# Turning router rows with TensorE transpositions and VectorE additions, in place of float32 products with a matrix of ones

## Chip, cores and metric

One core of a Trainium2 chip runs the kernel. The time is the device time of one execution in microseconds (us), the median over several runs. The kernel is one launch with no work on the host in between.

## The reference

The input x has 8 samples of 128 tokens and 512 features, in float32. Two layers are added to it in turn. The first is a gated feed-forward network with low-rank adapters chosen by sample (width 1376), followed by an int8 layer of 512 to 512. The second is what this change is in, two mixtures of eight rank-16 adapters, one behind the other:

```python
def _L1_cond_ref(x, language_ids, W, Wr, A, B):
    base = jnp.einsum('btd,od->bto', x, W)
    logits = jnp.einsum('btd,ed->bte', x, Wr) + bias[:, None, :]   # 5.0 at the sample's language
    topw, topi = jax.lax.top_k(logits, 2)
    weights = jax.nn.softmax(topw, axis=-1)
    ...
    return base + 2.0 * lora_out

def _L1_ffn_ref(x, W_base, b_base, W_router, A, B):
    base = xf @ W_base.T + b_base
    logits = xf @ W_router.T                  # xf: output of the first
    rw, sel = jax.lax.top_k(logits, 2)
    ...
    return (base + lora).reshape(bs, seq, -1)

x = x + _L1_ffn_ref(_L1_cond_ref(x, ...), ...)
```

## The kernel before, in words

Features lie on the partitions, tokens on the free axis: x is `XF`, four tiles of 128 features by two halves of 512 tokens (a half is 4 samples). Large products are made from float32r operands, each split in a high and a low part, so `product` issues three matmuls: high by high (L1044), high weights by low data (L1045), low weights by high data (L1046). `high` (L362, ScalarE) and `rest` (L675, VectorE) make the parts. All orders are written by hand: each engine has one program, and semaphores join them.

The second layer runs from about 230 us on. First TensorE multiplies weights of the two mixtures with each other (L1286, L1287), so that both routers can be applied to the same x: the second router's logits are a part linear in x, and a part from the first mixture's gated hidden values `gh` by a small matrix `RB`. `RT` holds for each of the 4 feature tiles 32 columns: 8 of the first router high, 8 of the second high, 8 of the second low, 8 of the first low. `route(h)` (L1294, matmuls at L1298 and L1299) gives `ROUTE`, 32 rows by 512 tokens for a half, and ScalarE copies it to SBUF as `route_t` (`copy_route`, L632).

The choice of experts needs tokens on the partitions. `logits_1(h)` (L1310) turns 128 tokens at a time: `route_t`'s slice, 32 rows by 128 tokens, is the loaded operand, and the moving one is `sum_parts`, a 32x16 matrix of zeros and ones from the constants. Column e adds row e and its low-part row, so that 16 finished columns per sample come out, in bank `LOGITS`. `second_of(h)` (L1323, matmul at L1329) later adds `gh` by `RB` to the second eight of them, in the same columns.

TensorE's order around it: `route(0)`, `hidden_1(0)`, `logits_1(0)`, `route(1)`, `hidden_1(1)`, `logits_1(1)`, `hidden_2(0)`, `last_main(0, 0)`, `spread(0)`, `last_main(0, 1)`, `spread(1)`, `second_of(0)`, `hidden_2(1)`, `last_main(0, 2)`, `second_of(1)`, `last_main(0, 3)`, four `last_first`, `spread(2)`, two of `last_main` and `last_first` for half 1, four `last_second`, `spread(3)`, and the rest of half 1. `last_main`, `last_first` and `last_second` make the output in banks. A large product here has 512 moving columns; `hidden_2` and `last_main` have twelve each, `last_first` and `last_second` three each. `spread(n)` (L1332) waits for the gates of choice n and lays them on the adapters' rows for `gated`.

VectorE's order: `choose(0)`, `choose(1)`, `gated(0)`, `gated(1)`, `choose(2)`, `choose(3)`, `gated(2)`, two output tiles, `gated(3)`, the other output tiles. `choose(n)` (L970) is a router (0 and 1: the first, of half 0 and 1; 2 and 3: the second). It waits for `logits_done`, moves the logits from PSUM to `logit` (L977 adds the language bias, L979 copies) and signals `logits_read`; then it takes the eight largest and their indices, the gap of the two first (ScalarE takes the exponential, `exp_gap`, L640), and some ten short steps to the gates, each chained with `link` (the next waits until the one before has written), up to the last `GSL` at L1004 with `gates_done`. `gated(n)` (L1008) multiplies hidden values by the spread gates.

TensorE waits for `logits_read` in `logits_1(1)` and in `second_of`, and for the gates in `spread`. The constants `cst` come in one transfer issued on POOL's queue (L345), behind the wait for the first half of x.

Of the kernel before, what the change touches and what calls it, by code (L numbers as in the profile page):

```python
# [10 lines left out]
ALU = mybir.AluOpType  # L11
ACT = mybir.ActivationFunctionType

P = 128
# [4 lines left out]
HS = B // HALVES  # L19
# [5 lines left out]
E = 8  # L25
# [15 lines left out]
RC = 4 * E  # L41
# [3 lines left out]
C_BIAS = C_IOTA + E  # L45
C_OWN = C_BIAS + 2 * KD
C_ID = C_OWN + HS * NB
C_SEL = C_ID + 2 * E
CONSTS = C_SEL + P
WARMUP = 14  # L50
SCRATCH = 2048
# [21 lines left out]
def build(nc, x, ids, consts, a_gu, a_dn, b_gu, b_dn, w_gu, w_dn, q_w, q_scale, routers, l1_s, l1_v, out):  # L73
    with ExitStack() as ctx:
# [3 lines left out]
        def at(name, kb, shape, dt=F32):  # L78
            return nc.alloc_sbuf_tensor_at(name, shape, dt, offset=int(kb * KB))

        def ring(name, kb, n, shape, dt, step):
            return [at(f"{name}{i}", kb + i * step, shape, dt) for i in range(n)]


        cst = at("cst", 2.5, [P, CONSTS])
        SEL = at("SEL", 3.5, [P, P], F32R)
        lang_bias = at("lang_bias", 4, [P, B, E])
# [2 lines left out]
        lang_i = at("lang_i", 4.53125, [P, B], I32)  # L90
        lang_f = at("lang_f", 4.5625, [P, B])
        warm = at("warm", 4.59375, [P, 1])
        logit = at("logit", 4.75, [P, HS, E])
        top8 = at("top8", 4.875, [P, HS, E])
        top8_i = at("top8_i", 5, [P, HS, E], U32)
# [11 lines left out]
        RB = at("RB", 6.28125, [P, E])  # L107
# [62 lines left out]
        gh = ring("gh", 180.5, 2, [P, TOK], F32, 2)  # L170
        GHH = ring("GHH", 184.5, 4, [P, TOK], F32R, 2)
        GHL = ring("GHL", 192.5, 4, [P, TOK], F32R, 2)
        route_t = at("route_t", 200.5, [RC, TOK])
# [1 line left out]
        pair_mask = cst[:, C_PAIR:C_PAIR + HS]  # L175
        down_mask = cst[:, C_DOWN:C_DOWN + HS]
        own_block = cst[:, C_OWN:C_OWN + HS * NB]
        sum_parts = cst[0:RC, C_ID:C_ID + 2 * E]
        iota_e = cst[:, C_IOTA:C_IOTA + E]

        PB = [ctx.enter_context(nc.psum_tensor(f"bank{i}", [P, TOK], F32)) for i in range(8)]
# [2 lines left out]
        ROUTE, GATET, LOGITS = PB[6], PB[5], PB[4]  # L184
# [4 lines left out]
        def sems(*names):  # L189
            return [sem(n) for n in names]  # L190
# [20 lines left out]
        route_done, route_copied, logits_done, logits_read, gap_done, exp_done, gates_done = sems(  # L211
            "route_done", "route_copied", "logits_done", "logits_read", "gap_done", "exp_done", "gates_done")
# [6 lines left out]
        def f32(ap):  # L219
            return ap.bitcast(F32)  # L220
# [5 lines left out]
        def rt(k, n=RC, first=0):  # L226
            return RT[:, k * P + first:k * P + first + n]
# [438 lines left out]
        def _(dve):  # L666
            count = [0]

            def link(ins):
                count[0] += 1  # L670
                ins.then_inc(chain, 1)
                dve.wait_ge(chain, count[0])

            def rest(dst, src, hi):
                return nc.vector.tensor_tensor(dst, src, f32(hi), ALU.subtract)  # L675
# [159 lines left out]
            for c in range(PLAIN, FC):  # L835
# [30 lines left out]
                if c == 5:  # L866
                    nc.vector.tensor_copy(SEL[:, :], cst[:, C_SEL:C_SEL + P]).then_inc(sel_ready, 1)
                if c == 7:
                    dve.wait_ge(bd_hi, 3)
                    rest(BD2[64:128, :, :], bd_raw[:, :, :], BD1[0:64, :, :]).then_inc(bd_lo, 1)  # L870
                if c == 8:
                    dve.wait_ge(rt_hi, 1)
                    for k in range(KD):
                        last = rest(rt(k, E, 3 * E), rt_raw[:, k, :], rt(k, E))
# [59 lines left out]
            for n in range(FC + 4, ITEMS):  # L934
                split_wd(n)
                split_act1(n)
                j = n - FC - 4
# [32 lines left out]
            def choose(n):  # L970
                i, h = divmod(n, 2)
                dve.wait_ge(logits_done, n + 1)
                if n:
                    dve.wait_ge(logits_read, n)
                route = LOGITS[:, h * HS * 2 * E:(h + 1) * HS * 2 * E].rearrange("p (j c) -> p j c", c=2 * E)
                if i == 0:
                    nc.vector.tensor_tensor(logit[:, :, :], route[:, :, 0:E], lang_bias[:, h * HS:(h + 1) * HS, :], ALU.add).then_inc(logits_read, 1)  # L977
                else:
                    nc.vector.tensor_copy(logit[:, :, :], route[:, :, E:2 * E]).then_inc(logits_read, 1)  # L979
                dve.wait_ge(logits_read, n + 1)  # L980
                for j in range(HS):
                    last = nc.vector.max(top8[:, j, :], logit[:, j, :])
                link(last)
                nc.vector.tensor_tensor(gap[:, :, :], top8[:, :, 1:2], top8[:, :, 0:1], ALU.subtract).then_inc(gap_done, 1)
                for j in range(HS):
                    last = nc.vector.max_index(top8_i[:, j, :], top8[:, j, :], logit[:, j, :])
                link(last)
                link(nc.vector.tensor_copy(top2_f[:, :, :], top8_i[:, :, 0:2]))
                nc.vector.tensor_tensor(onehot[:, :, :, :], cst[:, C_IOTA:C_IOTA + E].unsqueeze(1).unsqueeze(1).to_broadcast([P, HS, 2, E]),
                                        top2_f[:, :, :].unsqueeze(3).to_broadcast([P, HS, 2, E]), ALU.is_equal)  # L990

                dve.wait_ge(exp_done, n + 1)
                link(nc.vector.tensor_scalar(half_sum[:, :, :], gap_e[:, :, :], 0.5, 0.5, ALU.mult, ALU.add))
                link(nc.vector.reciprocal(gate2[:, :, 0:1], half_sum[:, :, :]))
                link(nc.vector.tensor_tensor(gate2[:, :, 1:2], gate2[:, :, 0:1], gap_e[:, :, :], ALU.mult))
                link(nc.vector.tensor_tensor(chosen[:, :, :, :], onehot[:, :, :, :], gate2[:, :, :].unsqueeze(3).to_broadcast([P, HS, 2, E]), ALU.mult))
                link(nc.vector.tensor_tensor(gates[:, :, :], chosen[:, :, 0, :], chosen[:, :, 1, :], ALU.add))
                link(nc.vector.transpose(gates_t[:, :], gates[:, :, :].rearrange("p j e -> p (j e)")))
                link(nc.vector.tensor_copy(GTH[:, :], gates_t[:, :]))
                link(rest(GTL[:, :], gates_t[:, :], GTH[:, :]))  # L1000
                if n >= 2:
                    dve.wait_ge(gatet_done, n - 1)
                for wide, narrow in ((GSH[h], GTH), (GSL[h], GTL)):
                    last = nc.vector.tensor_tensor(wide[:, :, :], f32(narrow[:, :]).unsqueeze(1).to_broadcast([P, HS * NB, BLK]),  # L1004
                                                   own_block.unsqueeze(2).to_broadcast([P, HS * NB, BLK]), ALU.mult)
                last.then_inc(gates_done, 1)
# [16 lines left out]
            for m in range(ZT):  # L1023
                split_z(m)
            choose(0)
            choose(1)
            gated(0)
            gated(1)
            choose(2)
            choose(3)  # L1030
            gated(2)
# [10 lines left out]
        def _(pe):  # L1042
            def product(bank, wh, wl, mh, ml, start, stop=False):
                nc.tensor.matmul(bank, wh, mh, start=start, stop=False, skip_group_check=True)  # L1044
                nc.tensor.matmul(bank, wh, ml, start=False, stop=False, skip_group_check=True)  # L1045
                return nc.tensor.matmul(bank, wl, mh, start=False, stop=stop, skip_group_check=True)  # L1046
# [226 lines left out]
            for m in range(ZT):  # L1273
# [5 lines left out]
                for k in range(KD):  # L1279
# [5 lines left out]
                    for w, v, first, final in ((sh, vh, k == 0, False), (sh, vl, False, False), (sl, vh, False, k == KD - 1)):  # L1285
                        nc.tensor.matmul(one[:, 0:CUT], w, v[:, 0:CUT], start=first, stop=final, skip_group_check=True)  # L1286
                        last = nc.tensor.matmul(two[:, 0:ZN - CUT], w, v[:, CUT:ZN], start=first, stop=final, skip_group_check=True)  # L1287
# [22 lines left out]
            def logits_1(h):  # L1310
                pe.wait_ge(route_copied, h + 1)
                if h:
                    pe.wait_ge(logits_read, h)
                for j in range(HS):
                    c = 2 * E * (h * HS + j)
                    last = nc.tensor.matmul(LOGITS[:, c:c + 2 * E], route_t[:, j * P:(j + 1) * P], sum_parts, start=(h == 0 and j == 0), stop=False, skip_group_check=True)  # L1316
                last.then_inc(logits_done, 1)

            def hidden_2(h):
# [3 lines left out]
            def second_of(h):  # L1323
                pe.wait_ge(gh_lo, h + 1)
                product(HID[2 + h][:, :], ZH[:, KD, D:SN], ZL[:, KD, D:SN], GHH[h][:, :], GHL[h][:, :], False, True).then_inc(hid_done, 1)
                pe.wait_ge(logits_read, h + 2)
                for j in range(HS):
                    c = 2 * E * (h * HS + j) + E
                    last = nc.tensor.matmul(LOGITS[:, c:c + E], gh[h][:, j * P:(j + 1) * P], RB[:, :], start=False, stop=True, skip_group_check=True)  # L1329
                last.then_inc(logits_done, 1)  # L1330

            def spread(n):  # L1332
# [67 lines left out]
def _const_table(np):  # L1400

    t = np.zeros((P, CONSTS), np.float32)
    row = np.arange(P)[:, None]
    sample = np.arange(HS)[None, :]
    t[:, C_PAIR:C_PAIR + HS] = (row % PAIR // RANK == sample % 2) * LORA_SCALE
    t[:, C_DOWN:C_DOWN + HS] = (row % (HS * RANK) // RANK == sample) * LORA_SCALE
    t[:, C_IOTA:C_IOTA + E] = np.arange(E)

    t[:, C_OWN:C_OWN + HS * NB] = row % BLK // E * NB + row // BLK == np.arange(HS * NB)[None, :]
    part = np.concatenate([np.eye(2 * E), np.eye(2 * E)[np.r_[E:2 * E, 0:E]]])  # L1410
    t[0:RC, C_ID:C_ID + 2 * E] = part
    t[:, C_SEL:C_SEL + P] = row % E == np.arange(P)[None, :] // RANK
    return t

# [59 lines left out]
```

## Time and profile before

| | us |
|---|---|
| median of 3 runs | 306.2 |
| lowest, highest | 306.15, 306.92 |
| profiled execution, its own time | 306.3 |
| its span, first to last instruction | 304.5 |

Over the span TensorE's matmuls are busy for 299.2 us, its weight loads for 248.1, VectorE for 189.7, ScalarE for 138.8, POOL for 8.5. The granted TensorE clock is 1.00 of full speed.

How to read it: matmuls are pipelined, so the busy time of TensorE counts records that overlap, and the time that one costs is the distance from its start to the next one's. PE is TensorE's matmul, PEld its weight load, DVE VectorE, ACT ScalarE, SP the queue of most transfers. What stands in brackets behind a row is the idle time of the engine before it and what ended it.

### The profile page before, as it was taken

What the parts mean: (1) busy time and instruction counts of PE and PEld (TensorE: products, weight loads), DVE (VectorE), ACT (ScalarE), POOL (GpSimd) and SP (SyncE); (2) the same over time, 40 slices, a digit from 0 to 9 for tenths busy, and PEclk for the clock granted to TensorE, in tenths of its full rate; (3) what the DMA queues carried; (4) which work ended last, traced back from release to release, by engine and by line L of the source; (5) the groups of instructions that cost most, each with busy time, mean ns of one, the idle gap of its engine ahead of it and who ended that gap; (6) DMA issues with size and microseconds to landing.
All of it is one profiled execution on the core that took longest, in us unless ns stands there. A gap on an engine that the chain in (4) does not pass through costs nothing.

```text
span 304.5 us, 4213 instructions
## 1 busy us (share of the span) xinstructions
PE 299.2 (98%) x1408; PEld 248.1 (81%) x1408; DVE 189.7 (62%) x382; ACT 138.8 (46%) x250; POOL 8.5 (3%) x21
## 2 busy tenths in 40 slices
PE   8999999999999999999999999999999999999995
PEld 6798887888888888888888878788889977888884
DVE  1599899736658575866546568756745226666162
ACT  4579957515465655555463644744404224011000
POOL 0400000000000000000000000000000000000000
PEclk9999999999999999999999999999999999999999
DMA  5826532423130404031024647200000000000033
GB/s 170 285 76 177 179 96 73 129 71 105 35 122 19 127 11 134 17 110 36 17 52 165 232 174 305 77 0 2 0 0 3 0 0 2 0 0 2 0 139 138
DMA packets 13575, 24.96 MB, mean 82 GB/s; under 512 B 2994, under 2 KB 6466, under 8 KB 13170
## 3 DMA queue, kind: packets, MB, share of 16 engines
q1 hardware_dynamic: 12722, 22.37, 22.3%
q0 software_dynamic: 832, 2.33, 3.0%
q8 instruction: 11, 0.18, 0.3%
q14 instruction: 10, 0.08, 0.1%
HBM read 21.41 MB, written 2.10 MB: 77 GB/s over the span
## 4 chain that ended last, share of the span: by engine, by line
PE 84%; DVE 5%; DMA 4%; ACT 3%; issue 2%; SPq 0%; ACTq 0%
PE bank L1044 22%; PE bank L1045 22%; PE bank L1046 22%; PE bank L1286 4%; PE bank L1064 3%; PE bank L1287 2%; DMA wd_raw<-in_w_dn 2%; DMA XF<-in_x 2%; PE bank L1116 1%; PE bank L1117 1%; DVE act L750 1%; PE bank L1316 1%; PE bank L1298 1%; PE bank L1059 1%; PE bank L1058 1%
## 5 line engine op out<-in xcount | busy, mean ns | idle before, releaser
L1044 PE MATMUL bank<-PH,WSH 128*128 128x512 f32 x88 | 34.7, 394 | 0.3 <-ACT bank L362 0.2
L1045 PE MATMUL bank<-PL,WSH 128*128 128x512 f32 x88 | 34.5, 392 | 0.0
L1046 PE MATMUL bank<-PH,WSL 128*128 128x512 f32 x88 | 34.3, 389 | 0.0
L1044 PE MATMUL bank<-TXH,WSH 128*128 128x512 f32 x64 | 25.0, 391 | 0.0
L1045 PE MATMUL bank<-TXL,WSH 128*128 128x512 f32 x64 | 25.0, 390 | 0.0
L1046 PE MATMUL bank<-TXH,WSL 128*128 128x512 f32 x64 | 24.9, 389 | 0.0
L1044 PEld LDWEIGHTS bank<-PH,WSH 128*128 128x128 f32 x88 | 16.6, 188 | 3.9 <-ACT bank L362 0.6
L1046 PEld LDWEIGHTS bank<-PH,WSL 128*128 128x128 f32 x88 | 16.5, 188 | 3.6
L1045 PEld LDWEIGHTS bank<-PL,WSH 128*128 128x128 f32 x88 | 16.6, 189 | 2.7
L425 ACT ACTIVATE sil<-bank 128x512 f32<-128x512 f32 x22 | 12.8, 594 | 12.1 <-PE bank L1064 12.1
L362 ACT ACTIVATE A0H<-act 128x512 fp32r<-128x512 f32 x11 | 6.9, 630 | 22.5 <-DVE act L759 21.0
L1045 PE MATMUL bank<-A0L,WDH 128*128 128x512 f32 x44 | 17.2, 390 | 0.0
L1046 PE MATMUL bank<-A0H,WDL 128*128 128x512 f32 x44 | 17.2, 390 | 0.0
L1044 PE MATMUL bank<-A0H,WDH 128*128 128x512 f32 x44 | 17.1, 389 | 0.0
L362 ACT ACTIVATE PH<-XF 128x512 fp32r<-128x512 f32 x16 | 9.3, 624 | 16.8 <-PE bank L1046 11.6
L675 DVE TENSOR_TENSOR WSL<-w_sum,WSH 128x1024 fp32r<-128x1024 f32 (+2 forms) x10 | 11.2, 1118 | 8.6 <-ACT WSH L362 8.5
L1044 PE MATMUL bank<-PH,ZH 128*128 128x512 f32 x40 | 15.9, 398 | 0.0
L1064 PEld LDWEIGHTS bank<-RGU,BGU 96*128 96x128 f32 x88 | 14.1, 190 | 2.1
L362 ACT ACTIVATE snap<-bank 128x512 f32<-128x512 f32 x16 | 9.6, 598 | 13.3 <-PE bank L1046 13.3
L1046 PE MATMUL bank<-PH,ZL 128*128 128x512 f32 x40 | 15.6, 390 | 0.0
L1045 PE MATMUL bank<-PL,ZH 128*128 128x512 f32 x40 | 15.6, 390 | 0.0
L1064 PE MATMUL bank<-RGU,BGU 96*128 96x256 f32 x88 | 14.8, 283 | 0.0
(204 smaller groups left out, 718.4 us busy)
## 6 DMA issues: line engine op xcount, KB each, us to landing
wd_raw<-in_w_dn SPq DMA_DIRECT2D x22, 256.0 KB, 2.9
w_raw<-in_w_gu SPq DMA_DIRECT2D x9, 512.0 KB, 3.5
out_t<-XF SPq DMA_DIRECT2D x8, 256.0 KB, 2.1
v_raw<-in_l_v SPq DMA_DIRECT2D x1, 1792.0 KB, 8.4
s_raw<-in_l_s SPq DMA_DIRECT2D x1, 1536.0 KB, 6.2
b_raw<-in_b_gu SPq DMA_DIRECT2D x88, 16.0 KB, 1.7
BGU<-BGU POOLq DMA_DIRECT2D x9, 128.0 KB, 2.2
XF<-in_x SPq DMA_DIRECT2D x4, 256.0 KB, 5.4
```

The source lines that it names most:

```text
L362: return nc.scalar.activation(dst, src, ACT.Copy)
L425: nc.scalar.activation(sil[h][:, :], gate[:, :], ACT.Silu).then_inc(sil_done[h], 1)
L675: return nc.vector.tensor_tensor(dst, src, f32(hi), ALU.subtract)
L750: nc.vector.tensor_tensor(dst, sil[h][:, :], PB[PLAIN_BANKS[c, h][1]][:, :], ALU.mult).then_inc(act_done[h], 1)
L1044: nc.tensor.matmul(bank, wh, mh, start=start, stop=False, skip_group_check=True)
L1045: nc.tensor.matmul(bank, wh, ml, start=False, stop=False, skip_group_check=True)
L1046: return nc.tensor.matmul(bank, wl, mh, start=False, stop=stop, skip_group_check=True)
L1058: nc.tensor.matmul(TGU[h][:, cols], both, PH[:, k, toks], start=(k == 0), stop=(k == KD - 1), skip_group_check=True)
L1059: last = nc.tensor.matmul(TGU[h][0:2 * PAIR, cols], both[:, 0:2 * PAIR], PL[:, k, toks], start=False, stop=(k == KD - 1), skip_group_check ...
L1064: last = nc.tensor.matmul(bank[:, p * QT:(p + 1) * QT], BGU[c % 2][:, 2 * h + p, g * P:(g + 1) * P], RGU[:, h, 2 * g + p, :], start=False, ...
L1286: nc.tensor.matmul(one[:, 0:CUT], w, v[:, 0:CUT], start=first, stop=final, skip_group_check=True)
L1287: last = nc.tensor.matmul(two[:, 0:ZN - CUT], w, v[:, CUT:ZN], start=first, stop=final, skip_group_check=True)
```

## The change

`logits_1` transposes the slices of `route_t` with a 32x32 identity from the constants, so that all 32 rows come out as 32 columns per sample, parts not added. `second_of` writes its product to columns of its own, started anew, in place of accumulating. `choose` adds the parts on VectorE: for the first router high with bias, then low (two instructions where there was one); for the second a copy of the high part, then the low part, then the product of `second_of` (three where there was one), with a `link` between them. There are two new small tiles for the sums in between. The identity makes the constants 16 columns longer.

```diff
-C_SEL = C_ID + 2 * E
+C_SEL = C_ID + RC
...
+        part_l = at("part_l", 4.625, [P, HS, E])
+        part_m = at("part_m", 6.3125, [P, HS, E])
...
-        sum_parts = cst[0:RC, C_ID:C_ID + 2 * E]
+        ident = cst[0:RC, C_ID:C_ID + RC]
...
-                route = LOGITS[:, h * HS * 2 * E:(h + 1) * HS * 2 * E].rearrange("p (j c) -> p j c", c=2 * E)
+                route = LOGITS[:, h * HS * RC:(h + 1) * HS * RC].rearrange("p (j c) -> p j c", c=RC)
                 if i == 0:
-                    nc.vector.tensor_tensor(logit[:, :, :], route[:, :, 0:E], lang_bias[:, h * HS:(h + 1) * HS, :], ALU.add).then_inc(logits_read, 1)
-                else:
-                    nc.vector.tensor_copy(logit[:, :, :], route[:, :, E:2 * E]).then_inc(logits_read, 1)
+                    link(nc.vector.tensor_tensor(part_l[:, :, :], route[:, :, 0:E], lang_bias[:, h * HS:(h + 1) * HS, :], ALU.add))
+                    nc.vector.tensor_tensor(logit[:, :, :], part_l[:, :, :], route[:, :, 3 * E:RC], ALU.add).then_inc(logits_read, 1)
+                else:
+                    c = 2 * HS * RC + h * HS * E
+                    link(nc.vector.tensor_copy(part_l[:, :, :], route[:, :, E:2 * E]))
+                    link(nc.vector.tensor_tensor(part_m[:, :, :], part_l[:, :, :], route[:, :, 2 * E:3 * E], ALU.add))
+                    nc.vector.tensor_tensor(logit[:, :, :], part_m[:, :, :], LOGITS[:, c:c + HS * E].rearrange("p (j c) -> p j c", c=E), ALU.add).then_inc(logits_read, 1)
...
-                    c = 2 * E * (h * HS + j)
-                    last = nc.tensor.matmul(LOGITS[:, c:c + 2 * E], route_t[:, j * P:(j + 1) * P], sum_parts, start=(h == 0 and j == 0), stop=False, skip_group_check=True)
+                    c = RC * (h * HS + j)
+                    last = nc.tensor.transpose(LOGITS[:, c:c + RC], route_t[:, j * P:(j + 1) * P], ident)
...
-                    c = 2 * E * (h * HS + j) + E
-                    last = nc.tensor.matmul(LOGITS[:, c:c + E], gh[h][:, j * P:(j + 1) * P], RB[:, :], start=False, stop=True, skip_group_check=True)
+                    c = 2 * HS * RC + E * (h * HS + j)
+                    last = nc.tensor.matmul(LOGITS[:, c:c + E], gh[h][:, j * P:(j + 1) * P], RB[:, :], start=True, stop=True, skip_group_check=True)
...
-    part = np.concatenate([np.eye(2 * E), np.eye(2 * E)[np.r_[E:2 * E, 0:E]]])
-    t[0:RC, C_ID:C_ID + 2 * E] = part
+    t[0:RC, C_ID:C_ID + RC] = np.eye(RC)
```

## Rows read from the trace of the kernel before

**Rows 1.** The page: busy time by engine; the chain that ended last, by engine.
```profile
PE 299.2 (98%) x1408; PEld 248.1 (81%) x1408; DVE 189.7 (62%) x382; ACT 138.8 (46%) x250; POOL 8.5 (3%) x21
...
PE 84%; DVE 5%; DMA 4%; ACT 3%; issue 2%; SPq 0%; ACTq 0%
```

**Rows 2.** Waits of TensorE, whole run, longest first: us, times, longest.
```profile
PE bank L1150 <- POOL idle L342: 1.3, 1, 1.3
PE bank L1159 <- DVE PL L675: 0.2, 1, 0.2
```

**Rows 3.** Busy time in two windows, with the granted clock (PEclk, behind POOL).
```profile
250.73:252.04 1.31, 1.31 (x11) 0.96 (x9) 0.00 (x0) 0.87 (x2) 0.00 (x0) 1.00 0.00 0
256.44:257.75 1.31, 1.31 (x11) 0.97 (x9) 0.52 (x1) 0.60 (x1) 0.00 (x0) 1.00 0.00 0
```

**Rows 4.** The line L1316: durations in ns, smallest, median, largest.
```profile
L1316 PEld LDWEIGHTS bank<-cst,route_t x16: 181/187/187, 251.0 to 257.5; 32*128 32x128 f32 x16
L1316 PE MATMUL bank<-cst,route_t x16: 257/258/278, 251.0 to 257.6; 32*128 32x16 f32 x16
```

**Rows 5.** Timeline of TensorE around the first `logits_1`: start, duration, instruction.
```profile
250.50 0.39 PE L1045 MATMUL bank<-PL,SWH 128*128 128x512 f32 x1
250.73 0.39 PE L1046 MATMUL bank<-PH,SWL 128*128 128x512 f32 x1
...
251.05 0.96 PEld L1316 LDWEIGHTS bank<-cst,route_t 32*128 32x128 f32 x8 [0.35 <-issue]
...
251.82 0.19 PEld L1316 LDWEIGHTS bank<-cst,route_t 32*128 32x128 f32 x1
...
252.04 0.11 PEld L1298 LDWEIGHTS bank<-PH,RT 128*32 128x32 f32 x1
```

**Rows 6.** Timeline of TensorE around the products of the first `second_of`.
```profile
267.40 1.08 PEld L1329 LDWEIGHTS bank<-RB,gh 128*128 128x128 f32 x8
...
268.29 0.19 PEld L1329 LDWEIGHTS bank<-RB,gh 128*128 128x128 f32 x1
...
268.43 0.49 PE L1044 MATMUL bank<-PH,ZH 128*128 128x512 f32 x1
```

**Rows 7.** Timeline of VectorE, the start of `choose(0)`.
```profile
252.15 0.19 DVE L977 TENSOR_TENSOR logit<-bank,lang_bias 128x32 f32<-128x32 f32 x1 [3.82 <-PE bank L1316]
...
252.37 0.37 DVE L982 MAX8 top<-logit 128x8 f32<-128x8 f32 x4
```

**Rows 8.** Timeline of VectorE, the start of `choose(2)`.
```profile
269.65 0.18 DVE L979 COPY logit<-bank 128x32 f32<-128x32 f32 x1
```

**Rows 9.** Gates written (L1004), `spread` loads (L1336), `gated` (L1013): lines, then timeline.
```profile
L1004 DVE TENSOR_TENSOR GSL<-GTL,cst x4: 683/684/685, 256.3 to 279.8; 128x512 fp32r<-128x512 f32 x4
...
L1336 PEld LDWEIGHTS bank<-GSH,SEL x4: 187/188/188, 263.1 to 290.8; 128*128 128x128 f32 x4
...
261.98 0.69 DVE L1004 TENSOR_TENSOR GSL<-GTL,cst 128x512 fp32r<-128x512 f32 x1
...
263.97 0.69 DVE L1013 TENSOR_TENSOR gh<-hid,bank 128x512 f32<-128x512 f32 x1 [1.30 <-PE bank L1337]
...
266.27 0.19 PEld L1336 LDWEIGHTS bank<-GSH,SEL 128*128 128x128 f32 x1
...
273.78 0.69 DVE L1004 TENSOR_TENSOR GSL<-GTL,cst 128x512 fp32r<-128x512 f32 x1
...
280.87 0.19 PEld L1336 LDWEIGHTS bank<-GSH,SEL 128*128 128x128 f32 x1
...
281.74 0.69 DVE L1013 TENSOR_TENSOR gh<-hid,bank 128x512 f32<-128x512 f32 x1 [1.24 <-PE bank L1337]
```

**Rows 10.** The constants: transfer, its issue, and the first line that reads them.
```profile
cst<-in_consts POOLq DMA_DIRECT2D x1, 92.0 KB, 2.4
...
L345 POOL DMA_DIRECT2D cst<-in_consts x1: 682/682/682, 9.5 to 9.5; - x1
...
L718 DVE TENSOR_TENSOR TM<-TB,cst x2: 683/684/684, 21.7 to 25.9; 64x512 f32<-64x512 f32 x2
```

## The prediction

> **What bounds the kernel now.** I read the page first. TensorE is busy for 98% of the span, VectorE for 62%, and the chain that ended last is TensorE's for 84% [rows 1]. Then the waits of TensorE over the whole run: apart from 1.3 us ahead of its warm-up products none is longer than 0.2 us, and those lie far from this change [rows 2]. So TensorE's order of work is the time: whatever leaves its queue here shortens the run, unless a wait opens, and work added to VectorE costs nothing so long as its result is early. The granted clock is 1.00 in the stretch of the change, the level of 2.4 GHz [rows 3].
>
> **Part 1: what leaves TensorE.** `logits_1` has four float32 products for each half, eight in all. The row of the line counts sixteen weight loads and sixteen matmuls [rows 4]: each product is run twice, on a load of 128 columns each time, and a matmul of only 16 columns. Next I look at starts. The last large product ahead starts at 250.73, the eight loads start between 251.05 and 251.82, and the next line's first load at 252.04 [rows 5]. So the 1.31 us are an entry of 0.32, seven steps of 0.77 / 7 = 0.110 us, and an exit of 0.22. The second half shows the same 1.31 (256.44 to 257.75), with the same count of loads [rows 3]. The step is set by the load: the other float32 products, with 8 moving columns instead of 16 but again 128 columns loaded, have a mean near it as well, (268.29 - 267.40) / 7 = 0.13 with their entry inside [rows 6], while the 32-column weights of the router load in 0.11 us instead of 0.19 [rows 5].
>
> A transposition only moves bits through, so I take it to run once: one load of the same 128 columns, one matmul of 32 columns. That leaves four steps less in each half, 2 x 4 x 0.110 = **0.88 us**. Entry and exit I keep: they are there at a change from 128 rows to 32 and back, and transpositions load 32 rows too. That the moving side grows from 16 to 32 columns I cost at nothing; a 512-column product takes a step of 0.23 us (250.50 to 250.73) [rows 5], so 16 columns more are some 0.01 us, and they lie under the next load.
>
> No row shows a transposition on TensorE, so its step is bounded. Below: 0.110, the load's own pace. I look for nothing shorter, as the same columns are loaded. If the transpositions also did without the slow entry and exit, the stretches would lose more: 0.32 instead of 0.23 and 0.22 instead of 0.11, twice, is 0.40 us on top, a gain of 1.28. Above: 0.22, the step from the last load of this line to the next line's first load, the nearest row in which a load isn't taken ahead of the matmul before it [rows 5]. Then four single passes last as long as eight double ones, and the gain is nothing. I take 0.110, since all these loads of the same operand have it, in both halves.
>
> By the rows a small matmul's record lasts 0.258 us though one starts every 0.110 [rows 4, 5]: the duration is not the step. The Trainium skill, page "TensorE: Matmul & The Clock Gate", section "Part 4: PE-mode transpose", has a transposition at about 275 ns inside a kernel, which speaks against this change: taken as a step, eight would be 2.2 us, at 306.6. No run here has shown one yet; I read that figure as a duration like the 0.258, which is why it doesn't enter the sum. The same page, section "Terms", calls the transposition mode four times faster for float32, which sides with one pass.
>
> **Part 2: what comes to VectorE.** The first router's logits take one more addition in `choose(0)` and `choose(1)`, the second's two more in `choose(2)` and `choose(3)`. Each has the shape of the addition that is there, 128x32 from PSUM: 0.19 us, and with the chained wait behind it 0.22 (252.15 to 252.37) [rows 7]. Six of them are 1.3 us of VectorE. Ahead of whom? Behind them in VectorE's queue come the choice, the gates and then `gated`, and TensorE waits for the gates in `spread`:
> - gates of `choose(0)`: written at 256.3 + 0.68 = 257.0, their `spread` loads at 263.1. Slack 6.1 us.
> - gates of `choose(1)`: 261.98 + 0.69 = 262.67 against 266.27. Slack 3.6, to which 0.22 is added and no more, because `choose(1)` itself starts when TensorE gives it the transpositions: both shift together.
> - gates of `choose(2)`: 274.47 against 280.87, slack 6.4; of `choose(3)`: 280.5 against 290.8, slack 10.3 [rows 9].
>
> `gated(0)` and `gated(2)` were released by `spread` after VectorE had been idle for 1.30 and 1.24 us [rows 9], so the 0.22 or 0.44 in front of them disappear there. TensorE also waits for `logits_read`. The first reading is over at 252.34 [rows 7], and needed when the second half's stretch begins, after 256.44 [rows 3]. The third is over at 269.83 [rows 8], and needed behind the 24 large products of `hidden_2(1)` and `last_main(0, 2)`, over 5 us after `second_of(0)`. Additions in front leave some 4 us. ScalarE's `exp_gap` moves with the choice. Cost on the path: 0. If that cover were gone, two halves would expose 0.22 to 0.44 each.
>
> **Part 3: what moves without a price.** The second router's products get columns of their own and start them anew: the same eight double passes. The identity makes the constants' transfer, 92 KB now with 2.4 us to landing [rows 10], 8 KB longer (16 more floats in 128 rows). It is issued once, behind the first half of x on POOL's queue, with four transfers of x and one of the ids behind it; VectorE reads the constants first at 21.7 us, and the issue is at 9.5 [rows 10], so some 0.2 us more go unseen. Everything behind the change, tail and stores included, hangs on TensorE and shifts with it.
>
> **Sum.** The profiled execution took 306.3 us, a span of 304.5 and 1.8 around it. Less 0.88 is 305.4. The median of the runs shown is 306.2, 0.1 below it (306.15 to 306.92), so the forecast against it is **305.3 us**. 0.3% of 306.2 is 0.92 us, about what a measurement of this kernel can tell from no change; my gain is 0.29%, a hair inside. That decides between "faster" and "same" less by the mechanism than by a tenth of a microsecond.
>
> **Rivals.**
> - *More than the passes goes*: the loads of transpositions, or of what follows them, are taken ahead, and entry and exit shrink. Gain 1.28, 304.9 us. For it: behind a float32 product the next line is slow even when all 128 rows are used (the large product at 268.43 lasts 0.49 us instead of 0.39) [rows 5, 6], so part of the exit belongs to float32 products rather than to 32 rows. Against it: the entry is late only with 32 rows. Chance 15%.
> - *The step is the record*: each transposition starts when the matmul record ahead ends, every 0.258 us. Eight are 2.06 where sixteen steps are 1.76: 0.3 us slower, 306.5 us, inside what can't be told from no change. For it: no row shows the mode's step. Against it: records of 0.258 start every 0.110 in this line [rows 4, 5]. This is where the Trainium skill's 275 ns, page "TensorE: Matmul & The Clock Gate", would lead. Chance 8%.
> - *Nothing is gained*: a transposition's load isn't overlapped with the matmul ahead (step 0.22), or it is run in two passes after all, and the change doesn't do what it says. 306.2. For it: no row shows the mode. Against: the eight loads of this line overlap freely. Chance 12%, ends between included.
> - *Slower*: in `logits_1` each transposition runs alone, its load and then its matmul, 0.187 + 0.258 = 0.45 us by the line's rows [rows 4]. Eight are 3.56 where sixteen steps are 1.76: 1.8 us slower, 308.0 us. It decides from a step of 0.22 us upwards, and is measurable (0.92 us) from 0.34. Against it: nothing else in this kernel runs so. Chance 8%.
> - *VectorE becomes the bound*: it would have to be over 3.6 us late ahead of the second `spread`; the change adds 0.22. Chance 1%.
>
> My forecast has the other 56%. Around it, runs differ by about 0.1 us, so near half of its chance falls past 0.92. Faster: 0.26 of the forecast and 0.15 of the first rival, 0.41. Slower by over 0.3%: 0.08. Same: 0.51. The range reaches from the first rival (304.9, less 0.1 of scatter: 304.8) past the case of no gain (306.2) to that of the record as a step (306.5), and leaves out the serial case.
>
> **What the changed profile would show.** The line of the transpositions with 8 loads and 8 matmuls instead of 16 and 16; from the last large product's start to the next line's, 0.87 us in place of 1.31; the loads 0.11 apart. Two more additions in each second choice, 0.2 us each, with the `spread` products without idle time ahead and `gated(0)` still released by them. TensorE's list of waits without a new entry. I am wrong if the line still has 16 loads, if its loads lie 0.2 us or more apart, if entry or exit differ by over 0.1 us, or if TensorE waits for the gates or `logits_read`.

## The result, and the profile after

| | before | changed |
|---|---|---|
| median, us (6 runs each) | 306.21 | 304.66 |
| lowest, highest | 306.02, 306.92 | 304.05, 305.00 |
| ratio, 95% interval | | 0.9945, 0.9931 to 0.9959 |
| profiled execution: span | 304.5 | 302.9 |

The change is faster by 1.55 us, 0.5% (0.4 to 0.7% by the interval). The forecast was 0.88 us, 305.3, in a range of 304.8 to 306.5: the direction and the place are right, the size isn't, and the time lies 0.14 us under the range.

The line of the transpositions in the changed kernel (its durations in ns: smallest, median, largest), which answers to [rows 4]:

```profile
L1322 PEld LDWEIGHTS bank<-cst,route_t x8: 133/136/137, 250.7 to 256.0; 32*128 32x128 f32 x8
L1322 PE MATMUL bank<-cst,route_t x8: 220/222/243, 250.7 to 256.0; 32*128 32x32 f32 x8
```

There are 8 loads and 8 matmuls where there were 16 and 16, as forecast. But the load has also become shorter, 136 ns in place of 187, for the same 128 columns. Its timeline and the two stretches, from the last large product's start to the next line's first instruction, answer to [rows 5] and [rows 3]:

```profile
250.40 0.39 PE L1052 MATMUL bank<-PH,SWL 128*128 128x512 f32 x1
...
250.71 0.32 PEld L1322 LDWEIGHTS bank<-cst,route_t 32*128 32x128 f32 x4 [0.35 <-issue]
...
250.90 0.14 PEld L1322 LDWEIGHTS bank<-cst,route_t 32*128 32x128 f32 x1
...
251.07 0.11 PEld L1304 LDWEIGHTS bank<-PH,RT 128*32 128x32 f32 x1
...
251.33 0.39 PE L1305 MATMUL bank<-PL,RT 128*16 128x512 f32 x1
```

```profile
250.40:251.07 0.67, 0.67 (x6) 0.32 (x4) 0.00 (x0) 0.25 (x1) 0.00 (x0) 1.00 0.00 0
255.47:256.15 0.68, 0.68 (x7) 0.32 (x5) 0.68 (x2) 0.26 (x1) 0.00 (x0) 1.00 0.00 0
```

Read it as before: an entry of 0.31 us, three steps of (250.90 - 250.71) / 3 = 0.063, an exit of 0.17. Together 0.67 where the forecast had 0.87 and the kernel before 1.31. The first stretch is 0.64 us shorter, the second 0.63, both together 1.27. The granted clock, behind the idle POOL, is 1.00 in both.

VectorE's additions and what stands behind them answer to [rows 7 to 9]:

```profile
251.18 0.19 DVE L979 TENSOR_TENSOR part_l<-bank,lang_bias 128x32 f32<-128x32 f32 x1 [3.19 <-PE bank L1322]
...
251.41 0.19 DVE L980 TENSOR_TENSOR logit<-part_l,bank 128x32 f32<-128x32 f32 x1
...
260.61 0.69 DVE L1010 TENSOR_TENSOR GSL<-GTL,cst 128x512 fp32r<-128x512 f32 x1
262.39 0.69 DVE L1019 TENSOR_TENSOR gh<-hid,bank 128x512 f32<-128x512 f32 x1 [1.09 <-PE bank L1343]
263.85 0.69 DVE L677 TENSOR_TENSOR GHL<-gh,GHH 128x512 fp32r<-128x512 f32 x1 [0.77 <-ACT GHH L364]
...
268.07 0.18 DVE L983 COPY part_l<-bank 128x32 f32<-128x32 f32 x1
268.29 0.19 DVE L984 TENSOR_TENSOR part_m<-part_l,bank 128x32 f32<-128x32 f32 x1
268.51 0.19 DVE L985 TENSOR_TENSOR logit<-part_m,bank 128x32 f32<-128x32 f32 x1
```

One step of VectorE is 0.22 to 0.23 us as forecast, and `gated(0)` is still released by TensorE's `spread`, after 1.09 us of idle time where there were 1.30. TensorE's waits have no new entry (the second was there before too, on L1044), and the 0.2 us on L1159 of [rows 2] is gone:

```profile
PE bank L1156 <- POOL idle L344: 1.3, 1, 1.3
PE bank L1050 <- ACT bank L364: 0.2, 1, 0.2
```

The stretches explain 1.27 of the 1.6 us between the two spans. Laid side by side by start, the two executions' matmuls lie apart in the first 15 us, which evens out to 0.06 us; the rest shows at one place, still ahead of the changed code. In the profile of the kernel before TensorE waited there:

```profile
194.22 0.39 PE L1046 MATMUL bank<-A1Hb,WDL 128*128 128x512 f32 x1
194.76 0.47 PE L1116 MATMUL bank<-A1H,ADN 128*128 128x512 f32 x1 [0.15 <-DVE A1L L675]
195.07 0.40 PE L1117 MATMUL bank<-A1L,ADN 128*64 128x512 f32 x1
```

and in the changed kernel it didn't:

```profile
194.28 0.39 PE L1052 MATMUL bank<-A1Hb,WDL 128*128 128x512 f32 x1
194.51 0.39 PE L1122 MATMUL bank<-A1H,ADN 128*128 128x512 f32 x1
194.74 0.40 PE L1123 MATMUL bank<-A1L,ADN 128*64 128x512 f32 x1
```

The kernel before came into this place 0.06 us earlier and left it 0.33 later. Whether that belongs to the change, and whether 0.063 is the step of a transposition, the experiments ask.

### The profile page after: what moved, and what is told of

Its sections match the earlier page's. It is cut to its first block, busy times and chain, and to the rows that moved or that the text cites. A ratio compares the mean times of both kernels' runs of the same rounds, so it can differ in the third digit from the quotient of the medians.

```text
span 302.9 us, 4203 instructions
## 1 busy us (share of the span) xinstructions
PE 298.0 (98%) x1400; PEld 247.5 (82%) x1400; DVE 190.9 (63%) x388; ACT 138.9 (46%) x250; POOL 8.6 (3%) x21
## 4 chain that ended last, share of the span: by engine, by line
PE 93%; DVE 3%; ACT 2%; issue 1%; POOL 0%; ACTq 0%; POOLq 0%
PE bank L1050 24%; PE bank L1051 24%; PE bank L1052 24%; PE bank L1292 4%; PE bank L1070 3%; PE bank L1293 2%; PE bank L1156 2%; PE bank L1123 2%; PE bank L1122 2%; DVE act L752 1%; PE bank L1304 1%; PE bank L1065 1%; PE bank L1064 1%; PE bank L1305 1%; PE bank L1163 1%
```

## Experiments

**The kernel before, once more.** No edit.

> The kernel before, unchanged, once more. The changed kernel was 1.55 us faster by the medians, but its two stretches of transpositions show 0.64 us less each, 1.28 together; the other 0.33 us lie at 194.5 us, where TensorE waited in the profile of before (a weight tile behind a large transfer) and not in that of after. Theory A (the wait is chance, it comes and goes between executions of one kernel): ratio 1.000, and this profile may have the wait or not. Rival B (the wait belongs to the kernel before, and the change removed it): the wait of 0.2 to 0.3 us is there at 194.5 us again. If this profile is without it, span near 304.2, B falls.

Ratio 1.0001 (0.9992 to 1.0011). Its waits of TensorE:

```profile
PE bank L1150 <- POOL idle L342: 1.3, 1, 1.3
PE bank L1044 <- DVE act L750: 0.4, 1, 0.4
PE bank L1044 <- ACT bank L362: 0.2, 1, 0.2
```

The wait at 194.5 us isn't there, nor in full in any later profile; the changed kernel with 64 rows, below, has 0.2 us of it. Another of 0.4 us is here, at 35 us, which neither of the first two profiles has, and with it the span is 304.4. So such waits come and go between executions of one kernel, and rival B falls: the 0.33 us between the two first profiles are no part of the change.

**A product with the identity.**

```diff
-  last = nc.tensor.transpose(LOGITS[:, c:c + RC], route_t[:, j * P:(j + 1) * P], ident)
+  last = nc.tensor.matmul(LOGITS[:, c:c + RC], route_t[:, j * P:(j + 1) * P], ident, start=True, stop=True, ...)
```

> The changed kernel with one edit: the identity is applied by an ordinary float32 product instead of a transposition; VectorE's six additions stay. Theory A (all of the gain is the transposition's: half the passes, and 0.063 instead of 0.110 us for each): 16 loads and 16 matmuls again, each stretch 1.31 us, time 306.2, or 305.9 without the chance wait at 194.5. Rival B (something else in the change gains, the constants or the order of transfers): stretches at 1.31 but a time of 304.9 to 305.3.

305.87 us, ratio 1.0005 (0.9996 to 1.0014): the whole gain is gone. The line is back at the old counts and the old load, with 32 moving columns in place of 16:

```profile
L1322 PEld LDWEIGHTS bank<-cst,route_t x16: 181/187/187, 250.7 to 257.2; 32*128 32x128 f32 x16
L1322 PE MATMUL bank<-cst,route_t x16: 271/271/292, 250.7 to 257.3; 32*128 32x32 f32 x16
```

Its first stretch goes from 250.42 to 251.74, 1.32 us. So neither the constants nor VectorE's part gains anything, and 16 moving columns more cost 0.01 us. It also has VectorE's six additions without their reward, and is not slower than before.

**Each transposition twice.**

```diff
+  for _ in range(2):
       last = nc.tensor.transpose(LOGITS[:, c:c + RC], route_t[:, j * P:(j + 1) * P], ident)
```

> The changed kernel with each transposition issued twice, 16 in all, the same result written over itself. Theory A (a transposition costs a step of 0.063 us, entry and exit are paid once for each stretch): each stretch 0.67 + 4 x 0.063 = 0.92 us, 0.5 us slower than the changed kernel (305.2). Rival B (the step is the load's 0.110 as I forecast, and the short stretch comes from entry and exit): 4 x 0.110 more, 0.88 us slower (305.5).

305.18 us, ratio 0.998 (0.997 to 0.999), against 304.5 to 304.7 for the changed kernel: 0.5 to 0.65 us more, between the 0.5 of theory A and the 0.88 of rival B. The trace decides. The stretch is 0.93 us, where theory A had 0.92 and rival B 1.11:

```profile
250.77:251.70 0.93, 0.93 (x11) 0.57 (x9) 0.00 (x0) 0.50 (x1) 0.00 (x0) 1.00 0.00 0
```

**64 rows in place of 32.**

```diff
-  route_t: [32, 512], ident: 32x32, output 32 columns
+  route_t: [64, 512], ident: 64x64, output 64 columns
```

> The changed kernel with the transposed operand widened from 32 to 64 rows (rows 32 to 63 are what lies in memory; their 32 columns are written over by the next transposition or product, so the result is the same). Theory A (the late entry of 0.31 us, 0.09 more than the usual step of 0.23, comes of a load of 32 rows behind one of 128): entry shrinks to 0.23, and the exit may shrink too: each stretch 0.55 to 0.60 us. Rival B (the late entry belongs to any operand of fewer than 128 rows, or to the change of data type): stretch stays at 0.67 or grows by the 32 columns more, up to 0.75.

304.78 us, ratio 0.9967 (0.9955 to 0.9979). Rival B: the stretch goes from 250.31 to 251.02, 0.71 us, and its loads still begin 0.31 us behind the last product's start:

```profile
250.31 0.39 PE L1052 MATMUL bank<-PH,SWL 128*128 128x512 f32 x1
...
250.62 0.32 PEld L1322 LDWEIGHTS bank<-cst,route_t 64*128 64x128 f32 x4 [0.35 <-issue]
```

Four loads last 0.32 us as with 32 columns, so 64 moving columns don't set the step either.

**The changed kernel, once more.** No edit.

> The changed kernel, unchanged, once more, on the chip and in the call of the three below, as their common reference. Theory A (the transpositions give 1.28 us, the rest of the 1.55 was chance waits elsewhere): 1.28 us under the kernel before, a ratio of 0.9958, inside 0.995 to 0.997. Rival B (the change also gains 0.3 us elsewhere): 0.9945 to 0.995 once more.

304.53 us against 305.88, ratio 0.9956 (0.9942 to 0.9970): 1.35 us, near theory A's 1.28. The interval holds the first result too, so the times alone don't settle it. The two repeated profiles do: laid side by side, their matmuls shift against each other in the first 15 us, at the wait at 35 us and in the two stretches, by 0.63 to 0.65 us each, and nowhere else by over 0.05. Rival B's 0.3 us have no place in the changed code.

**128 rows.**

```diff
-  route_t: [32, 512], ident: 32x32 in cst, output 32 columns
+  route_t: [128, 512], ident: 128x128 in a tile of its own, output 128 columns
```

> The changed kernel with the transposed operand widened to all 128 rows, with a 128x128 identity in a tile of its own (the junk columns are written over by what follows, so the result is the same). With 64 rows the entry stayed at 0.31 us. In the kernel before, the float32 products of second_of load 128 rows and their entry is 0.23. Theory A (any load of fewer than 128 rows behind one of 128 isn't taken ahead of the matmul before it): entry falls from 0.31 to 0.23 us, and by the second_of products the first load starts a full step earlier; each stretch 0.45 to 0.60 us, 0.1 to 0.4 us under the changed kernel. Rival B (a transposition is never loaded ahead of a float32r product): stretch 0.70 to 0.85 us, with 128 moving columns where there were 32, 0.1 to 0.4 us slower than the changed kernel.

304.55 us, ratio 0.9955 (0.9941 to 0.9969); the changed kernel measured beside it had 304.53, so neither theory's 0.1 us or more shows in the time. The trace tells them apart:

```profile
250.02 0.39 PE L1053 MATMUL bank<-PH,SWL 128*128 128x512 f32 x1
250.25 0.60 PE L1323 MATMUL bank<-ident,route_t 128*128 128x128 f32 x4
250.61 0.48 PE L1305 MATMUL bank<-PH,RT 128*32 128x512 f32 x1
250.92 0.39 PE L1306 MATMUL bank<-PL,RT 128*16 128x512 f32 x1
...
250.03 0.14 PEld L1323 LDWEIGHTS bank<-ident,route_t 128*128 128x128 f32 x1
...
250.26 0.14 PEld L1323 LDWEIGHTS bank<-ident,route_t 128*128 128x128 f32 x1
...
250.47 0.14 PEld L1323 LDWEIGHTS bank<-ident,route_t 128*128 128x128 f32 x1
...
250.58 0.11 PEld L1305 LDWEIGHTS bank<-PH,RT 128*32 128x32 f32 x1
```

```profile
L1323 PEld LDWEIGHTS bank<-ident,route_t x8: 138/139/141, 250.0 to 255.5; 128*128 128x128 f32 x8
L1323 PE MATMUL bank<-ident,route_t x8: 270/272/273, 250.3 to 255.6; 128*128 128x128 f32 x8
```

The first transposition starts a usual step of 0.23 us behind the product, and its load lies beside that product (from 250.03). The stretch is 0.59 us in place of 0.67. Theory A holds for the entry. Its gain in time fails to come, because the step grew: behind the first, the loads lie (250.58 - 250.26) / 3 = 0.11 us apart, in place of 0.063. The load's record is as short as before (139 ns against 136), so the load itself doesn't explain that. Moving columns and rows were widened together here, and which of them makes the step 0.11 is open. The next line's first product is also slower, 0.48 us. Measured to the product behind it, the first half takes 0.90 us (250.02 to 250.92) against 0.93 in the changed kernel (250.40 to 251.33). It is the one version that is shorter than the changed kernel in the trace, by less than 0.2 us in both stretches, too little for the times.

**Without the additions.** The six additional instructions of `choose` are left out, and with them the low parts and the product of `second_of`.

```diff
-  link(tensor_tensor(part_l, route[0:E], lang_bias)); tensor_tensor(logit, part_l, route[3E:RC])
+  tensor_tensor(logit, route[0:E], lang_bias)
-  link(tensor_copy(part_l, route[E:2E])); link(tensor_tensor(part_m, part_l, route[2E:3E])); tensor_tensor(logit, part_m, LOGITS[c:])
+  tensor_copy(logit, route[E:2E])
```

> The changed kernel without VectorE's six additional instructions: the logits are the high parts alone, plus the language bias; the low parts and the product of second_of are left out of them. Theory A (VectorE's additions cost nothing): the time of the changed kernel within 0.15 us. Rival B (part of their 1.3 us is on the path): 0.2 us or more faster.

304.54 us, where the changed kernel has 304.53. Theory A: VectorE's additions cost nothing that can be measured.

**Twelve more additions in `choose(1)`.**

```diff
+  for _ in range(12 * h):
+      link(nc.vector.tensor_tensor(part_m[:, :, :], part_l[:, :, :], route[:, :, 3 * E:RC], ALU.add))
```

> The changed kernel with twelve more chained additions of the same shape in choose(1), 12 x 0.22 = 2.64 us more of VectorE, writing a scratch tile; the result is the same. It asks how much cover there was. My prediction took it from the second spread: slack now 264.69 - 261.30 = 3.4 us, so that 2.64 us would cost nothing. Theory A: a nearer consumer decides. gated(0) stands behind choose(1) in VectorE's queue, was idle for 1.09 us ahead of it, and its low part is written at 264.54 where TensorE's second_of loads it from 265.14 on, 0.6 us later; the cover is 1.7 us and 0.9 to 1.1 us show: TensorE waits ahead of second_of's products for the low part, time up by 0.8 to 1.1 us. Rival B (as I predicted): nothing shows.

305.51 us, 0.98 above the changed kernel; ratio 0.9987 (0.9978 to 0.9996). Theory A, and at the place it names. First the wait of TensorE's load, then the timeline of the two engines, and last the row of the changed kernel for the load that waits:

```profile
PEld bank L1052 <- DVE GHL L677: 1.0, 1, 1.0
```

```profile
263.88 0.68 DVE L1021 TENSOR_TENSOR gh<-hid,bank 128x512 f32<-128x512 f32 x1
265.33 0.69 DVE L677 TENSOR_TENSOR GHL<-gh,GHH 128x512 fp32r<-128x512 f32 x1 [0.77 <-ACT GHH L364]
...
265.13 0.39 PE L1345 MATMUL bank<-GSL,SEL 128*128 128x512 f32 x1
266.08 0.50 PE L1052 MATMUL bank<-GHH,ZH 128*128 128x512 f32 x1 [0.56 <-DVE GHL L677]
```

```profile
265.14 0.19 PEld L1050 LDWEIGHTS bank<-GHH,ZH 128*128 128x128 f32 x1
```

The second `spread` (265.13) runs behind its large products without a gap, while `second_of(0)`, right behind it, waits for the low part that `gated(0)` wrote at 266.02. `gated(0)` now has no idle time ahead. The cover was 2.64 - 0.98 = 1.7 us, which is the 1.09 of idle time ahead of `gated(0)` and the 0.6 from its low part (263.85 + 0.69 = 264.54) to the load at 265.14, and not the 3.4 that the second `spread` had left.

**Transpositions with shorter loads.**

```diff
+  for j in range(HS): nc.tensor.transpose(LOGITS[0:64, ...], route_t[:, j * P:j * P + 64], ident)
+  for j in range(HS): nc.tensor.transpose(LOGITS[0:32, ...], route_t[:, j * P:j * P + 32], ident)
   for j in range(HS): nc.tensor.transpose(LOGITS[:, ...], route_t[:, j * P:(j + 1) * P], ident)
```

> The changed kernel with, ahead of the four transpositions of each half, four of only 64 tokens and four of only 32 (same 32 moving columns, their results are written over by the real ones). It asks what sets the step of 0.063 us. Widening the moving side from 32 to 64 columns left it at 0.06. Theory A (the load's own pace, 128 columns in 0.063): steps near 0.03 us for 64 loaded columns and less for 32, so that the eight additional ones cost 0.13 to 0.25 us in each half. Rival B (a floor for each pair of load and matmul): all steps 0.06, 0.5 us in each half.

One run only, 305.12 us, so the times say little; the trace is read.

```profile
250.66 0.20 PEld L1322 LDWEIGHTS bank<-cst,route_t 32*64 32x64 f32 x4 [0.35 <-issue]
250.79 0.18 PEld L1325 LDWEIGHTS bank<-cst,route_t 32*32 32x32 f32 x4
250.90 0.33 PEld L1328 LDWEIGHTS bank<-cst,route_t 32*128 32x128 f32 x4
```

Four loads of 64 columns go from 250.66 to 250.79, 0.032 us each; four of 32 to 250.90, 0.028. Theory A: between 64 and 128 columns the step follows the load's columns. Below 64 it hardly falls on; what holds it there wasn't tried.

**The old products with 128 rows.**

```diff
-  sum_parts = cst[0:RC, ...];  route_t: [32, 512], ScalarE copies ROUTE[0:RC]
+  sum_parts = cst[:, ...];     route_t: [128, 512], ScalarE copies ROUTE[:, :]
```

> The kernel before with one edit: route_t has all 128 rows (ScalarE copies the whole bank, the rows behind 32 meet rows of zeros in the matrix of ones, so the result is the same); the float32 products stay. Theory A (a load of fewer than 128 rows isn't taken ahead of the matmul before it, whatever the type of pass; with 128 rows the transpositions' entry fell from 0.31 to 0.23 us and each stretch to 0.59): each stretch falls from 1.31 by 0.1 to 0.3 us, as in the second_of products of 128 rows, whose eight passes take 1.03; the kernel is 0.2 to 0.56 us faster than before. Rival B (the entry is late for float32 products of 16 columns for another reason): stretch 1.31 again, time unchanged.

305.29 us against 305.82, ratio 0.9976 (0.9966 to 0.9985), 0.5 us by the medians.

```profile
250.28 0.39 PE L1046 MATMUL bank<-PH,SWL 128*128 128x512 f32 x1
250.51 0.96 PE L1316 MATMUL bank<-cst,route_t 128*128 128x16 f32 x8
251.32 0.40 PE L1298 MATMUL bank<-PH,RT 128*32 128x512 f32 x1
...
250.29 1.08 PEld L1316 LDWEIGHTS bank<-cst,route_t 128*128 128x128 f32 x8
...
251.29 0.11 PEld L1298 LDWEIGHTS bank<-PH,RT 128*32 128x32 f32 x1
```

The stretch is 1.04 us in place of 1.31, the same eight passes. The first load lies beside the last large product (250.29), and behind the start of the last load (250.29 + 1.08 - 0.19 = 251.18) the next line's load comes after 0.11 us in place of 0.22. Theory A: rows of zeros up to 128 shorten the kernel before by about two fifths of what the transpositions do, with no other change.

## Why the prediction was wrong in size

**What bounds the kernel: right.** TensorE's queue is the time. What left it came off the end, 1.27 us by trace and 1.35 in the repeated comparison.

**Half of the passes: right.** 8 loads and 8 matmuls; four passes less in each half at 0.110 us are 0.44, the forecast's 0.88 in both. The product with the identity shows that this is the transposition's doing.

**The step of a transposition: this failed.** The prediction took 0.110 us with the words "I look for nothing shorter, as the same columns are loaded". It measured 0.063 by the loads and again when each was issued twice. The row of the old load was taken as the price of 128 columns, when it was the price of 128 columns in one of the two passes of a float32 product. Why a transposition's load is faster, no run shows. Three steps at 0.047 less are 0.14 us, and the exit fell from 0.22 to 0.17, the entry from 0.32 to 0.31. That is 0.20 in each half and 0.40 in both: 0.88 + 0.40 = 1.28, where the trace has 1.27.

**The lower end of the range** was hence set by the wrong mechanism. It came from the first rival, which also gave 1.28 us, but by an entry and exit that vanish; they stayed (0.31 and 0.17). That it has the same gain as the short step is coincidence. Both added up, the short step would have taken 6 x 0.047 = 0.28 us more off, a lower end of about 304.5; in the run with 128 rows, though, the early load came with a step of 0.11. And none of the signs of being wrong at the end of the prediction came about: they ask for 16 loads, a longer step, another entry or exit or a wait, and none for a shorter step.

**Entry and exit: right in their reason.** "They are there at a change from 128 rows to 32 and back" is what the runs show: the late first load stays with 64 rows and is gone with 128, for transpositions and for the old products alike, and with 128 rows the next line's load follows after 0.11 us for both. What stays with 128 rows is a slow first product of some next lines (0.48 us here, 0.49 in [rows 6]). The rival laid that to float32 products; it stands behind transpositions too.

**VectorE at nothing: right, by a wrong margin.** Leaving the additions out changes nothing (304.54 against 304.53). Twelve more show where the margin ends: the 3.6 us were taken from `spread(1)`, and the nearest consumer is `second_of(0)` by way of `gated(0)`, with 1.7 us. One part of it was among the rows read, the 1.30 us of idle time ahead of `gated(0)` [rows 9]; the other is the 0.6 from its low part to TensorE's use of it.

**The Trainium skill's 275 ns.** A transposition's matmul record lasts 0.222 us here, and one starts every 0.063; with 128 rows and 128 moving columns it lasts 0.272, and one starts every 0.11. The Trainium skill's figure ("TensorE: Matmul & The Clock Gate", "Part 4: PE-mode transpose"), about 275 ns for 128x128 in bf16, is of the record's kind; the rival that took it for a step falls. The Trainium skill's "4× faster for FP32" (same page, "Terms") was in the prediction as siding with one pass, and says more: from 8 x 0.110 = 0.88 us to 4 x 0.063 = 0.25 is a factor of 3.5, which one pass in place of two doesn't give.

**The scatter: too small.** The 1.27 us alone would have given 304.9, inside the range; the repeated 1.35 as well. That the median lay 0.14 under the range took the other 0.3 of the 1.55 too, which no profile ties to the change and the repeated comparison has only 0.1 of. The forecast allowed 0.1 us for it, where the runs of one kernel spread by 0.9. The kernel before had 306.21 in these six runs and 305.8 to 305.9 in all later ones. The profile that was read has a wait of 0.4 us at 194.5 us that no other has in full; whether the runs behind the median had it too isn't known.

## What to carry to other kernels

A price from the nearest row holds for that row's mode: where a change switches the mode of an instruction, a lower end below the old row belongs in the range, unless something rules it out. For work added to an engine with time to spare, follow its own queue to the next instruction that another engine's result feeds, and add up the slack there; the consumer of the edited value itself may be the later one. And when small operands stand between full ones on TensorE, look at the start of the first load: padding to 128 rows moved it beside the matmul ahead. For the products that was worth 0.5 us; for the transpositions the padding also made the step longer, and the times didn't show a gain.

## What the runs showed of the hardware

- A load of 128 float32 columns takes a step of 0.110 us in a float32 product's pass and 0.063 in a transposition; 64 columns 0.032, and 32 columns 0.028. The Trainium skill, "TensorE: Matmul & The Clock Gate", "LDWEIGHTS (loading the stationary operand)", gives the columns divided by 1.2 in ns, 107 for 128. The passes of products agree; the transpositions of 128 and 64 columns are faster, and at 32 columns, where the rule gives 27 ns, the measured 28 agrees.
- A first load of 32 or 64 rows behind products of 128 rows starts 0.31 us behind the last one's start; with 128 rows it starts with it, and the matmul follows a usual 0.23 us later. Seen in both halves, with 32 and 128 rows for transpositions and products, with 64 for transpositions.
- Moving 16 or 32 columns through a float32 product costs the same within 0.01 us for eight passes. A transposition takes the same step of 0.06 with 32 rows and 32 moving columns as with 64 and 64, and 0.11 with 128 and 128.
